# Softmax and weighted sums moved into the tensor-product loop of an edge-attention kernel

**Profile.** The page is one execution under the profiler, slowest core; times in us unless marked ns, Lnnn a source line. Parts: engine busy times, 40 slices in busy tenths (PEclk is TensorE's granted clock), DMA queues, the critical chain, the costliest instruction groups (busy, mean ns, idle before and its releaser), DMA issues. The chain is left out here.

```text
span 4176.1 us, 91064 instructions
## 1 busy us (share of the span) xinstructions
PE 3459.2 (83%) x26837; PEld 3260.5 (78%) x26837; DVE 2924.5 (70%) x4491; ACT 1249.7 (30%) x2950; POOL 2132.7 (51%) x2231
## 2 busy tenths in 40 slices
PE   2299999999982199999999999999999980577743
PEld 1288888888872099999999999999999970466632
DVE  5266666666650288888888888888888856666632
ACT  1033333333320033333333333333333330233320
POOL 4577777777755455555555555555555530011142
PEclk7699999999995599999999999999999995899975
DMA  6599999999970145544555544555554441488950
GB/s 235 185 281 281 281 279 279 279 279 280 280 224 16 53 125 140 138 136 135 139 140 140 140 135 137 136 140 140 140 138 135 137 111 18 144 263 258 263 147 20
DMA packets 978736, 723.27 MB, mean 173 GB/s; under 512 B 496506, under 2 KB 841931, under 8 KB 978407
## 3 DMA queue, kind: packets, MB, share of 16 engines
q1 hardware_dynamic: 701292, 548.79, 45.0%
q0 software_dynamic: 63840, 89.52, 8.9%
q10 hardware_dynamic: 213558, 84.47, 7.6%
HBM read 390.13 MB, written 333.01 MB: 173 GB/s over the span
## 5 line engine op out<-in xcount | busy, mean ns | idle before, releaser
L1305 ACT ACTIVATE z_hi<-bank 128x512 fp32r<-128x512 f32 (+1 forms) x1010 | 559.4, 595 | 1260.6 <-PE bank L1263 1260.6
L1237 POOL DMA_INDIRECT xg<-h_tab,src_i x808 | 811.1, 1004 | 225.1 <-issue 196.6
L762 POOL DMA_INDIRECT kv<-kv_tab,src_i x808 | 765.8, 948 | 273.7 <-issue 202.6
L1287 PE MATMUL bank<-C_hi,z_hi 128*128 128x256 f32 x4040 | 654.2, 292 | 0.0
L1247 POOL TENSOR_TENSOR kq<-kvs,q_of 128x512 f32<-128x512 f32 x202 | 262.0, 1297 | 675.4 <-DVE kvs L1356 675.4
L1287 PE MATMUL bank<-C_lo,z_hi 128*128 128x256 f32 x4040 | 602.2, 279 | 0.0
L1346 DVE TENSOR_TENSOR z_lo<-bank,z_hi 128x512 fp32r<-128x512 f32 x808 | 519.0, 684 | 118.6 <-ACT z_hi L1305 118.6
L1263 PE MATMUL bank<-ident,z 128*128 128x128 f32 x4040 | 541.7, 273 | 70.1 <-DVE z L1331 62.7
L1331 DVE TENSOR_TENSOR z<-xg,sh 128x1152 f32<-128x1152 f32 x404 | 555.7, 1376 | 9.7 <-DMA xg<-h_tab,src_i 9.7
L1287 PEld LDWEIGHTS bank<-C_lo,z_hi 128*128 128x128 f32 x4040 | 529.1, 188 | 0.0
L1287 PEld LDWEIGHTS bank<-C_hi,z_hi 128*128 128x128 f32 x4040 | 527.9, 189 | 0.0
(11 more groups left out here) (239 smaller groups left out, 4695.8 us busy)
## 6 DMA issues: line engine op xcount, KB each, us to landing
w_tab<-wsb SPq DMA_DIRECT2D x202, 512.0 KB, 3.3
win<-w_tab SPq DMA_DIRECT2D x202, 512.0 KB, 4.9
sum_edge<-rowt ACTq DMA_DIRECT2D x202, 272.0 KB, 3.2
q_edge<-zq SPq DMA_DIRECT2D x202, 256.0 KB
qs<-q_edge SPq DMA_DIRECT2D x202, 256.0 KB, 2.9
v_edge<-kvs SPq DMA_DIRECT2D x202, 256.0 KB, 3.3
vin<-v_edge SPq DMA_DIRECT2D x202, 256.0 KB, 3.2
sum_edge<-rows ACTq DMA_DIRECT2D x202, 136.0 KB
```

Of the source, the lines that this page charges most:

```text
L762: pool.indirect_dma_start(kv[b][:, q, :], None, kv0_tab, bass.IndirectOffsetOnAxis(ap=src_i[:, i * Q + q:i * Q + q + 1], axis=0))\
L1237: pool.indirect_dma_start(xg[b][:, q, :], None, h1_tab, bass.IndirectOffsetOnAxis(ap=src_i[:, i * Q + q:i * Q + q + 1], axis=0))\
L1287: ins = nc.tensor.matmul(bank[6 + q // 2][:, (q % 2) * 2 * O1:(q % 2 + 1) * 2 * O1], zt[b][:, c, e], ct[:, c, :], start=(n == 0), stop=(n ...
L1305: nc.scalar.activation(z_hi[b][f, k, :], bank[ZB[k]][f, :], ACT.Copy).then_inc(hi_out, 1)
```

**Old kernel.**

| | us |
|---|---|
| median of 3 runs | 4183.29 (4182.96 to 4183.66) |
| the profiled execution, its own time | 4178.13 |
| its span in the profile | 4176.1 |
| TensorE busy | 3459.2 (83%) |
| VectorE busy | 2924.5 (70%) |
| GpSimd busy | 2132.7 (51%) |
| ScalarE busy | 1249.7 (30%) |

**Reference program.**

```python
q = (tfn_features @ Wq).reshape(n, H, DQK)                      # H = 8, DQK = DV = 16
k = tensor_product(x_dst, edge_sh, wk, Cqk).reshape(-1, H, DQK)
v = tensor_product(x_dst, edge_sh, wv, Cv).reshape(-1, H, DV)
attn = jnp.einsum('ehd,ehd->eh', q[edge_src], k)
amax = jax.ops.segment_max(attn, edge_src, num_segments=n)
ex = jnp.exp(attn - amax[edge_src])
denom = jax.ops.segment_sum(ex, edge_src, num_segments=n)
alpha = ex / (denom[edge_src] + 1e-16)
upd = jax.ops.segment_sum(v * alpha[..., None], edge_src, num_segments=n)
out = tfn_features @ W_self + upd.reshape(n, OV) @ W_out        # then a batch norm over the nodes
```

**Change tried.** The tensor-product loop now does the whole work on an edge tile: logits, maximum of each segment within the tile, exponentials of the logits less that maximum, weighted values, and sums. The stages of softmax and of weighted sums are gone. A row that is stored per tile position now holds 128 sums, 8 denominators and 8 maxima (144 numbers instead of 136). The last stage rescales the pieces of a segment to a common maximum. A table of masks (-BIG where a new segment begins) is built in the first stage. The buffers of the loop that are used across iterations go from two to four, and the transposes of z use banks 0 to 2 only.

```diff
-            sh = [sb(f"sh{b}", [P, Q, S], F32, ph) for b in range(2)]
-            xg = [sb(f"xg{b}", [P, Q, D], F32, ph) for b in range(2)]
+            RING = 4
+            sh = [sb(f"sh{b}", [P, Q, S], F32, ph) for b in range(RING)]
+            xg = [sb(f"xg{b}", [P, Q, D], F32, ph) for b in range(RING)]
...
-            ZB = [0, 1, 2, 5, 0]
-            ZB_FREE = [0, -3, -2, -1, 1]
+            ZB = [0, 1, 2, 0, 1]
+            ZB_FREE = [-1, 0, -2, 1, 2]
+            SHARED, SUMS = 3, 4
...
-                    pipelined(sp, [(load_sh, 3), (load_drow, 2), (load_q, 2), (store, -1), (load_w, 1)])
+                    pipelined(sp, [(load_sh, 3), (load_drow, 2), (load_q, 2), (load_mask, 1), (store, -4), (load_w, 1)], RING)
...
-                        pool.wait_ge(attn_ready, i + 1)
+                        need(pool, attn_ready, i)
...
-                    unrolled([(times_q, -1), (gather_x, 3)])
+                    unrolled([(times_q, -1), (gather_x, 4)], RING)
...
-                        need(pe, q_taken, i - 1)
+                        need(pe, below_ready, i - 1)
+                        need(pe, max_copied, i - 1)
...
-                    pipelined(pe, [(t_z(0), 1), (t_z(1), 1), (m_acc(0), 0), (t_z(2), 1), (t_z(3), 1), (m_acc(1), 0),
-                                   (t_z(4), 1), (spread_q, 0), (m_acc(2), 0), (m_acc(3), 0)])
+                    def turn_logits(it, i, b):
+                        pe.wait_ge(attn_ready, i + 1)
...
+                            pe.wait_ge(q_taken, i + 2)
+                        nc.tensor.transpose(bank[SHARED][0:Q * H1, 0:P], attn[b % 2][:, :], ident[:, :]).then_inc(attn_mm, 1)
+
+                    def turn_max(it, i, b):
+                        pe.wait_ge(seg_ready, i + 1)
+                        nc.tensor.transpose(bank[SHARED][:, 0:P], seg_max[:, :], ident[:, :])\
+                                 .then_inc(seg_mm, 1)
+
+                    def sums(it, i, b):
+                        pe.wait_ge(va_ready, i + 1)
+
+                        need(pe, rows_cp, i * 2)
+                        for q in range(Q):
+                            f = slice((q % 2) * (O1 + H1), (q % 2 + 1) * (O1 + H1))
+                            ins = nc.tensor.matmul(bank[SUMS + q // 2][:, f], same[b][:, q, :], va[b % 2][:, q, :],
+                                                   start=True, stop=True)
+                        ins.then_inc(sum_mm, 1)
+
+                    pipelined(pe, [(t_z(0), 1), (t_z(1), 1), (turn_max, -2), (sums, -3), (m_acc(0), 0), (t_z(2), 1),
+                                   (t_z(3), 1), (m_acc(1), 0), (t_z(4), 1), (spread_q, 0), (m_acc(2), 0),
+                                   (turn_logits, -1), (m_acc(3), 0)], RING)
...
-                    pipelined(act, [(hi(0), 1), (hi(1), 1), (hi(2), 1), (hi(3), 1), (hi(4), 1), (take_q, 0)])
+                    def copy_max(it, i, b):
+                        act.wait_ge(seg_mm, i + 1)
+                        act.wait_ge(below_ready, i + 1)
...
+                        nc.scalar.activation(rows[b][:, :, O1 + H1:F2], bank[SHARED][:, 0:Q * H1].rearrange(
+                            "p (q h) -> p q h", h=H1), ACT.Copy).then_inc(max_copied, 1)
+
+                    def weights(it, i, b):
+                        act.wait_ge(below_ready, i + 1)
...
+                        nc.scalar.activation(va[b % 2][:, :, O1:O1 + H1], below[b % 2][:, :].rearrange(
+                            "p (q h) -> p q h", h=H1), ACT.Exp).then_inc(exp_done, 1)
...
+                    pipelined(act, [(hi(0), 1), (hi(1), 1), (copy_max, -2), (weights, -2), (take_sums, -3), (hi(2), 1),
+                                    (hi(3), 1), (hi(4), 1), (take_q, 0)], RING)
...
+                    def segment_max(it, i, b):
+                        dve.wait_ge(attn_mm, i + 1)
+                        dve.wait_ge(mask_in[b], 16 * (it + 1))
+                        dve.tensor_tensor_scan(upto_max[:, :], mask[b][:, 0:P], bank[SHARED][0:Q * H1, 0:P], -BIG,
+                                               ALU.add, ALU.max).then_inc(upto_ready, 1)
+                        dve.wait_ge(upto_ready, i + 1)
+
+                        need(dve, seg_mm, i)
+                        rev = slice(None, None, -1)
+                        dve.tensor_tensor_scan(seg_max[0:Q * H1, rev], mask[b][:, 1:P + 1][:, rev], upto_max[:, rev], -BIG,
+                                               ALU.add, ALU.max).then_inc(seg_ready, 1)
+
+                    def subtract(it, i, b):
+                        dve.wait_ge(seg_mm, i + 1)
...
+                        dve.tensor_tensor(below[b % 2][:, :], attn[b % 2][:, :], bank[SHARED][:, 0:Q * H1], ALU.subtract)\
+                           .then_inc(below_ready, 1)
+
+                    def weigh(it, i, b):
+                        dve.wait_ge(exp_done, i + 1)
+                        dve.tensor_tensor(va[b % 2][:, :, 0:O1].rearrange("p q (h d) -> p q h d", d=DH),
+                                          kvs[b][:, :, O1:2 * O1].rearrange("p q (h d) -> p q h d", d=DH),
+                                          bcast(va[b % 2][:, :, O1:O1 + H1], 3, DH), ALU.mult).then_inc(va_ready, 1)
...
-                    pipelined(dve, [(product(1), -1), (lo(0), 1), (lo(1), 1), (outer(0), 2), (lo(2), 1), (lo(3), 1),
-                                    (outer(1), 2), (lo(4), 1), (logits, -1), (build, 1), (product(0), 0)])
+                    pipelined(dve, [(product(1), -1), (lo(0), 1), (lo(1), 1), (subtract, -2), (outer(0), 2), (lo(2), 1),
+                                    (lo(3), 1), (logits, -1), (weigh, -2), (outer(1), 2), (lo(4), 1), (build, 1),
+                                    (segment_max, -1), (product(0), 0)], RING)
...
-            A = sb("A", [P, U], F32, ph)
-            Fs = sb("Fs", [P, U], F32, ph)
...
-            vin = [sb(f"vin{b}", [P, Q * O1], F32, ph) for b in range(2)]
...
-                    carry_over(dve, step, last, full, cshift, F1, last_out)
+                    step(dve.tensor_tensor_scan(full[0:H1, MX, :], broken[:, :], last[0:H1, MX, :], -BIG, ALU.add, ALU.max))
...
+                    step(dve.tensor_tensor_scan(full[0:H1, EX, :], scale[:, 1, :], last[0:H1, EX, :], 0.0, ALU.mult, ALU.add))
...
+                    step(dve.tensor_tensor_scan(full[:, V, :], keep[:, :], last[:, V, :], 0.0, ALU.mult, ALU.add))
```

More of the change, by code:

```diff
@@ L48 @@
 F0 = D + H0
-F1 = O1 + H1
+F2 = O1 + 2 * H1
+ML = P + 4
 def need(eng, sem, n):
@@ L652, in _ @@
                         step(dve.tensor_tensor(lo, whole, hi.bitcast(F32), ALU.subtract))
+                    dve.wait_ge(mask_zero, 1)
+                    for n, g0, g1 in ((P, 0, 6), (NT - 6 * P, 6, 7)):
+                        rows = rows_f[0:n, 0, :].rearrange("t (g p) -> t g p", p=P)[:, g0:g1, :]
+                        step(dve.tensor_tensor(differs[0:n, g0:g1, :], rows[:, :, 1:P], rows[:, :, 0:P - 1], ALU.not_equal))
+                        dve.tensor_scalar(mask_r[0:n, g0:g1, 1:P], differs[0:n, g0:g1, :], -BIG, None, ALU.mult)\
+                           .then_inc(mask_set, 1)
                     step(dve.tensor_copy(C_hi[D:2 * D, 4, :], C_hi[0:D, 4, :].bitcast(F32)))
@@ L965, in feature_parts @@
         def feature_parts(F):
-            return [(a, min(a + P, F)) for a in range(0, F, P)]
+            bounds = (0, O1, O1 + H1, F2) if F == F2 else (0, F)
+            return list(zip(bounds, bounds[1:]))
         def transpose_last_rows(pe, lrows, F, got, done):
@@ L1160, in _ @@
                     dve.tensor_scalar(cen[:, :, :], cen[:, :, :], 0.0, None, ALU.max).then_inc(h1_ready, 1)
-        attn = sb("attn", [P, NT * H1])
         ph = ExitStack()
         with ph:
-            sh = [sb(f"sh{b}", [P, Q, S], F32, ph) for b in range(2)]
-            xg = [sb(f"xg{b}", [P, Q, D], F32, ph) for b in range(2)]
+            RING = 4
+            sh = [sb(f"sh{b}", [P, Q, S], F32, ph) for b in range(RING)]
+            xg = [sb(f"xg{b}", [P, Q, D], F32, ph) for b in range(RING)]
             qs = [sb(f"qs1{b}", [P, Q, O1], F32, ph) for b in range(2)]
             drow = [sb(f"drow1{b}", [P, ST], I16, ph) for b in range(2)]
-            same = [sb(f"same1{b}", [P, Q, P], F32, ph) for b in range(2)]
+            same = [sb(f"same1{b}", [P, Q, P], F32, ph) for b in range(RING)]
+            mask = [sb(f"mask{b}", [Q * H1, ML], BF16, ph) for b in range(RING)]
+            attn = [sb(f"attn{b}", [P, Q * H1], F32, ph) for b in range(2)]
+            upto_max = sb("upto_max", [Q * H1, P], F32, ph)
+            seg_max = sb("seg_max", [P, P], F32, ph)
+            below = [sb(f"below{b}", [P, Q * H1], F32, ph) for b in range(2)]
+            va = [sb(f"va{b}", [P, Q, O1 + H1], F32, ph) for b in range(2)]
+            rows = [sb(f"rowt{b}", [P, Q, F2], F32, ph) for b in range(RING)]
             z = [sb(f"z{b}", [P, Q, S * D], F32, ph) for b in range(2)]
@@ L1175, in gnn @@
             wsb = [sb(f"win{b}", [P, Q, 2 * O1], F32, ph) for b in range(2)]
```

(117 more changed lines are left out.)

295 lines of the change are left out of this document (66 added, 229 removed).

**Estimate beforehand.** TensorE was taken to set the loop's pace, with VectorE nearly full too and some mutual waiting in the fused loop. 4183 - 580 + 323 + 20 + 4 = 3950 us, between 3865 and 4085.

**Outcome.** The edit saved 8.5% of the run time.

The changed kernel takes 3827.18 us (3822.08 to 3827.35) against 4183.12 us of the kernel before in the same runs: ratio 0.9148, 95% interval 0.9132 to 0.9164, so 356 us less. The forecast was 3950 us with a range from 3865: the direction is right, the gain is larger than the range allowed.

The account below looks back on a forecast made before the run.

Parts of the forecast that it names:

- Everything between the tensor-product loop and the final stage goes: Softmax and weighted-sums stages, up to the final stage's first gather at 4018.46: about 580 us removed.
- the moment that was read as the end of the loop's VectorE work: Start of the removed stretch: last VectorE work of the tensor-product loop, put 41.94 us before 3479.68.
- An iteration takes 11.2 us: Fused tensor-product loop: 1.6 us more than 9.6 per iteration, 202 times, 323 us added.
- TensorE's own sum: Fused loop: eight passes, some 0.9 us, and two small transposes, 0.2 us, bring TensorE to about 10.7 us per iteration.
- The allowance of 0.5 us for waiting: Fused loop: nearly full engines sharing one bank wait for each other a little, so 11.2 us instead of 10.7.
- the hand-overs of the shared bank are exposed: Rival, fused loop: TensorE stops for scans and copies, iteration 12.7 us, kernel 4253 us; chance of slower 0.05.
- The final stage gets 20 us longer: Final stage: two exponentials, three scans over 808 tiles and rescaling of two arrays put 20 us on the path.
- The mask table adds 4 us: Start of the kernel: building the mask table adds about 4 us.

**Why the forecast had the direction right and the size wrong.**

The main cause of the measured outcome: two stages that took 603 us between the last path-tensor matmul and the final stage shrank to a drain of 14 us, while the tensor-product loop grew by 235 us, 1.16 us in each of 202 iterations. Of these, 1.13 are TensorE's own added passes: 0.92 for the eight of the sums and 0.21 for two transposes, by the starts of its weight loads. The final stage grew by 3.5 us and the first stages by nothing. That gives 350.5 us in the profiled spans and 356 us in the medians.

- *Everything between the tensor-product loop and the final stage goes, about 580 us.* Held: 588.7 us went, with the drain of the longer pipeline set against it. But the moment that was read as the end of the loop's VectorE work, 3437.7 us, is the end of a small copy that belongs to the softmax stage, the second line below; the loop's last VectorE instruction is the first line and ended at 3419.7. So the stretch was 599 us, and 580 came near because it left out the drain of 14 us as well.

```profile
3419.00 0.69 DVE L1363 TENSOR_REDUCE attn<-kq 128x32 f32<-128x512 f32 x1 [1.38 <-POOL kq L1247]
...
3437.47 0.28 DVE L1500 COPY selT<-bank 8x128 f32<-8x128 f32 x1 [15.37 <-PE bank L1432]
```

The softmax was 177 us with TensorE nearly idle: VectorE waited 42 us for a load of the destinations, ran four scans over 6528 columns in 55 us and seven other operations as wide in 40, and the rest was mostly the turning of the logits at both ends. The sums were 426 us, about 2.1 us for each of 202 iterations at a DMA share of 0.89, and the load held them: cutting it from 256 to 64 KB alone brought an iteration to 1.67 us. The part of the store was not separated. In the fused loop the values no longer go through DRAM, and the matrix of equal destinations is already there, so the same sums cost 0.92 us of TensorE. The Trainium skill, Perfetto Trace Analysis, Optimization Strategy, says that a kernel whose most-contended engine changes from one regime to the next may gain by interleaving the regimes; these traces agree, with DMA at 0.89 in the one loop and TensorE busy all the time at a DMA share of 0.50 in the other. The fusion also took out 512 KB of traffic an iteration, the store and the load of the values, and no run tells the two gains apart.
- *An iteration takes 11.2 us, 1.6 more, because TensorE needs 10.7, VectorE 10.2, and each waits for the other a little.* **This is the step that failed.** TensorE's own sum was right: 10.7 expected, 10.78 measured. VectorE's busy time was 9.8. The allowance of 0.5 us for waiting, 202 times 0.5 = 101 us, was not read from any row, and nothing of it came; with it at nothing the same sum gives 3849 us. With VectorE's weighting done twice the time rose by 6 us, or 14 us by the ratios to the kernel before, where 137 us would have come if VectorE set the pace. With its scans shortened from 128 to 8 columns the time stayed (3824.5 us). In both TensorE was busy for 1000 of 1000 us. With six of the eight sum passes taken off TensorE the time fell by 135 us, 0.66 us an iteration, although VectorE was then 96% busy.
- *If the hand-overs of the shared bank are exposed, an iteration takes 12.7 us and the kernel 4253 us.* It did not happen, but the mechanism is real. With only TensorE's transpose of the maxima moved ahead, right behind that of the logits, an iteration took 12.64 us and the kernel 4203 us, against 4175 us before the change, in one run. That 12.64 meets 12.7 is in part luck: the forecast had the scans and the copies exposed, and in this run TensorE waited for a comparison of 0.69 us and the two scans, and for no copy. What hides the hand-over in the change is its place: the last 14 path-tensor matmuls and the first two groups of z's transposes lie between the two turns, 2.5 us in the timeline, and the scans are done 0.7 us before TensorE comes to them.
- *The final stage gets 20 us longer.* It got 3.5 us longer. The added scans and exponentials of the carry run while GpSimd issues the 25 gathers of the nodes' own rows, one each 1.5 us, which bound that stretch before as well. Only the rescaling behind the last gather shows: 17.2 us from the landing of the last gather to the output transposes, against 14.2. In the chain of waits, before and then after:

```profile
4096.67 3.48 DMA car<-carry_tab,tile_i
...
4114.40 4.66 PE bank L1695 x20
```

```profile
3742.88 3.45 DMA car<-carry_tab,tile_i
...
3763.58 3.71 PE bank L1574 x16
```

- *The mask table adds 4 us.* It adds none: the first path-tensor matmul starts at 1473.1 us after and 1473.5 before.

Errors of 88 us (an iteration's size), 16 us (the final stage), 9 us (the removed stretch) and 4 us (the mask) all lie on the same side and make up 117 of the 123 us between 3950 and 3827; the rest is mostly the 5 us by which the medians differ more than the profiled spans. The range was centred on an iteration that no row showed.

The TensorE reading has a trap. The Trainium skill, Perfetto Trace Analysis, Identifying the Most-Contended Engine, says that busy time of pipelined matmuls is no good measure of how close TensorE is to its roofline, and asks for the busy share of the weight loads beside the arithmetic done. Here matmuls and weight loads both read 1000 of 1000 us, before and after, and neither says what an added pass costs. What sized an added pass was the distance between the starts of neighbouring groups, 0.92 us for eight passes, where the timeline gives 1.09 us as their duration.

What stays open: in the drain of 14 us TensorE waits 1.8 us for the last logits and 1.1 us for the last scans, and what banks of their own for the turned logits and maxima would save was not tried; it was not possible without freeing one, as the loop uses all eight. What held the loop of sums besides its load, and what of the gain is the traffic that went, is open too.

**What to carry to other kernels.**

When work is moved into a loop that one engine already fills, add only that engine's own passes, sized by the distance between starts, and put no surcharge for coupling on it as long as the others keep some room, as VectorE did here at up to 96%; then look in the order of each engine's program for how much of its work lies between the two ends of each round trip. Where that was more than the round trip, 2.5 us against 1.8 from the turned logits to the end of the second scan, it cost nothing; where it was less, the bubble was paid in every iteration, and it was enough to undo the whole gain. Taking out a separate stage that only loads again what the loop before had on chip can be worth more than its arithmetic: it cost 2.07 us an iteration for sums that take 0.92 us.

**What the runs showed of the hardware.**

- VectorE could be busy for 95.5% of the loop at next to no cost to TensorE: 10.79 us an iteration against 10.78 with VectorE at 90.8%. With six of TensorE's passes taken away VectorE reached 96%, and TensorE still had no gap.
- A scan costs twice a plain operation on as many columns: 13.76 us against 6.96 us for the subtraction of 6528 columns, the line below. The Trainium skill, DVE: opcode table, instruction layouts, handler registers and perf-mode slots, Datapath and trigger behaviour, says that the built-in scan runs at half throughput; the traces agree. On 128 columns it took 0.41 us, on 8 columns 0.16.

```profile
3574.42 6.96 DVE L1527 TENSOR_TENSOR A<-A,Fs 128x6528 f32<-128x6528 f32 x1
```

- The same 808 gathers of node rows held GpSimd for different times beside different work of VectorE: 1.00 us each on average in the kernel before (VectorE 87.6% busy in its loop), 1.03 us with the scans of 8 columns (87.0%), 1.19 us in the changed kernel (90.8%), 1.41 us with the weighting done twice (95.5%), but 1.25 us with six sum passes left out (96.0%), so it does not go by VectorE's busy share alone. GpSimd had room for it, so it cost no time here; no run looked for what they contend for. The groups of the changed kernel and of the one with the weighting twice, whole span:

```profile
L1270 POOL DMA_INDIRECT xg<-h_tab,src_i x808 | 959.2, 1187 | 221.3 <-issue 188.3
```

```profile
L1271 POOL DMA_INDIRECT xg<-h_tab,src_i x808 | 1140.0, 1411 | 221.6 <-issue 136.2 <-DVE attn L1452 59.4 <-POOLq L1038 6.6
```
